# 34 target columns a block instead of 39, two blocks copied out of PSUM at once, and a reordered first stage

**Trace summary.** One profiled execution on the slowest core, in us unless ns is written; L12 is line 12 of the kernel. 1 busy time (PEld: TensorE's weight loads), 2 busy tenths in 40 slices (PEclk: granted clock), 3 DMA queues, 4 the chain that ended last, 5 costly groups with the idle time before them and its releaser, 6 DMA issues. The chain is left out here.

```text
span 2505.4 us, 39223 instructions
## 1 busy us (share of the span) xinstructions
PE 2277.0 (91%) x13967; PEld 1858.2 (74%) x13968; DVE 1655.8 (66%) x3517; ACT 1253.7 (50%) x3207; POOL 769.5 (31%) x848
## 2 busy tenths in 40 slices
PE   4899999979999999888799989999989999987699
PEld 3799999965454545788688988888988898884444
DVE  4899999950000001799689988989999899893200
ACT  2799999940000000788355555555555555553300
POOL 2000000000000000000067777777777777750000
PEclk8899999989999999899899999999999999997799
DMA  4144445478688693655055455455545555440595
GB/s 101 39 146 145 135 116 158 145 224 296 224 323 287 239 315 118 121 117 115 25 159 165 144 161 160 144 157 147 165 139 166 145 158 164 139 141 27 181 302 183
DMA packets 450138, 409.29 MB, mean 163 GB/s; under 512 B 198650, under 2 KB 346980, under 8 KB 449930
## 3 DMA queue, kind: packets, MB, share of 16 engines
q1 hardware_dynamic: 406116, 298.75, 39.4%
q0 software_dynamic: 38656, 106.27, 14.4%
q10 hardware_dynamic: 5158, 1.61, 0.3%
HBM read 275.48 MB, written 110.58 MB: 154 GB/s over the span
## 5 line engine op out<-in xcount | busy, mean ns | idle before, releaser
L1598 POOL DMA_INDIRECT l_kv_rows<-rows_kv,src_i x784 | 741.7, 946 | 267.3 <-issue 232.4
L1052 PE MATMUL psum<-l_dense_in,l_h_rows 128*128 128x512 f32 (+1 forms) x1050 | 419.3, 549 | 15.9 <-DMA l_dense_in<-dense_w 15.9
L1783 PE MATMUL psum<-w_onehot,w_lo_weighted 128*128 128x200 f32 (+5 forms) x1960 | 395.1, 350 | 10.8 <-DVE w_onehot L1682 10.7
L1783 PEld LDWEIGHTS psum<-w_onehot,w_lo_weighted 128*128 128x128 f32 x1960 | 351.5, 200 | 44.9 <-DVE w_onehot L1682 13.8
L712 PE MATMUL psum<-w_onehot,w_lo_weighted 128*128 128x200 f32 (+5 forms) x1960 | 375.0, 338 | 4.6 <-DVE w_onehot L685 4.6
L1682 DVE TENSOR_SCALAR w_onehot<-psum,blk_key 128x200 f32<-128x200 f32 (+5 forms) x980 | 364.0, 414 | 0.0
L712 PEld LDWEIGHTS psum<-w_onehot,w_lo_weighted 128*128 128x128 f32 x1960 | 336.9, 191 | 24.9 <-DVE w_onehot L685 4.7
L1052 PEld LDWEIGHTS psum<-l_dense_in,l_h_rows 128*128 128x128 f32 x1050 | 182.2, 191 | 190.4 <-issue 174.3
L731 ACT ACTIVATE w_lo_weighted<-w_lo,blk_w 128x128 f32<-128x128 bf16 x980 | 312.3, 415 | 10.4 <-DVE w_lo L682 10.1
L1626 ACT ACTIVATE w_lo_weighted<-w_lo,blk_w 128x128 f32<-128x128 bf16 x980 | 307.5, 392 | 0.2 <-DVE w_lo L1676 0.2
L1096 DVE TENSOR_TENSOR l_layer_out<-psum,dinv_bcast 128x512 f32<-128x512 f32 (+1 forms) x21 | 13.1, 624 | 429.2 <-PE psum L1052 414.1
(11 more groups left out here) (278 smaller groups left out, 2839.1 us busy)
## 6 DMA issues: line engine op xcount, KB each, us to landing
l_dense_in<-dense_w SPq DMA_DIRECT2D x120, 1280.0 KB, 6.0
dense_w<-w_columns SPq DMA_DIRECT2D x25, 1600.0 KB
dense_w<-w_columns SPq DMA_DIRECT2D x12, 3200.0 KB, 12.1
counts<-w_count_columns SPq DMA_DIRECT2D x25, 800.0 KB
l_kv_rows<-rows_kv,src_i POOLq DMA_INDIRECT x784
l_q_window<-rows_q SPq DMA_DIRECT2D x196, 32.0 KB
rows_kv<-w_columns SPq DMA_DIRECT2D x5, 640.0 KB, 3.3
l_dense_in<-dense_w SPq DMA_DIRECT2D x20, 132.5 KB, 2.3
```

What stands on the lines that cost most here:

```text
L1052: last = nc.tensor.matmul(ps[i % 4][:, 0:w], HR[:, l % 2, h, :], RG[:, u % RING, h % HS, 0:w], start=(h == 0), stop=(h == NB - 1 and not o ...
L1598: pool.indirect_dma_start(out=KV[:, k, t, :], out_offset=None, in_=t_kv, in_offset=bass.IndirectOffsetOnAxis(ap=srcI[:, g, t:t + 1], axis= ...
L1783: last = nc.tensor.matmul(B_PS[j % 2][:, a:a + n], BLW[:, j % SL, t, :], BOH[:, j % SL, o:o + n], start=(t == 0), stop=(t == TB - 1), skip ...
```

**Starting point.**

| | before |
| --- | --- |
| time, median of 3 | 2511.75 us (2507.35 to 2512.39) |
| profiled execution: time, span | 2507.13 us, 2505.4 us |
| PE busy, share of the span | 2277.0 us, 91% |
| PE weight loads | 1858.2 us, 74% |
| DVE | 1655.8 us, 66% |
| ACT | 1253.7 us, 50% |
| POOL | 769.5 us, 31% |

**Task.**

```python
def reference(x, src, dst, edge_weight, edge_weight_n2, edge_weight1, ...):
    h = relu(layernorm(x)); x = x + L0(h, ...)   # three GCN convolutions, one normalised adjacency
    h = relu(layernorm(x)); x = x + L1(h, ...)   # attention: exp(clip(leaky_relu([h[src], h[dst]] @ ka)))
    h = relu(layernorm(x)); x = x + L2(h, ...)   # eight-head attention, batch norms, feed-forward
    h = relu(layernorm(x)); x = x + L3(h, ...)   # sum over edges of h[src] * norm * exp(-lam * dt)
    return x
# L0, for each of its three layers: out = segment_sum(norm[:, None] * (h @ W)[row], col) + b
```

**Change tried.** The windows of the five tiles shrink from 39 targets in all to 34. In the build, two neighbouring blocks share a pair of PSUM banks, and ACT copies both out with one instruction; the float32 product has two such pairs, the count product one, and the degree sums move to two other banks. ACT scales two blocks and then copies a pair, counts first. In the first stage the loads of x come first on ACT's queue, the layer norm of x runs ahead of the blocks' transposes with its ReLU on ACT, the loads of the rows of the edge list wait for the blocks' gathers, ACT makes all copies of the blocks out of PSUM and sums the coverage.

```diff
-WIN = [(0, 8), (2, 9), (5, 11), (9, 7), (12, 4)]
+WIN = [(0, 6), (2, 9), (6, 9), (9, 7), (13, 3)]
...
-        def centre(name, HT, SQ, RS):
+        def centre(name, HT, SQ, RS, by_act=False):
...
                     nc.scalar.activation(chunk(SQ, c), ps[c][:, 0:CH], ACT.Square).then_inc(sqd, 1)
+                    if by_act:
+                        nc.scalar.activation(chunk(HT, c), ps[c][:, 0:CH], ACT.Relu).then_inc(pos, 1)
...
-                for c in range(NC):
+                for c in () if by_act else range(NC):
...
# first stage: SyncE
+                    sp.wait_ge(blk_g[3], 32)
                     full, most = (NR - 1) * GE, (NR - 2) * GE
...
# first stage: ScalarE
+                    for a, z in ((0, NB // 2), (NB // 2, NB - 1)):
+                        act.dma_start(xrows[:, a:z, :], ...).then_inc(x_ld, 16)
+                    act.wait_ge(made, at["pad_x"])
+                    act.dma_start(xrows[0:N - (NB - 1) * P, NB - 1, :], ...).then_inc(x_ld, 16)
                     with nc.allow_non_contiguous_dma(reason="vectors of one value a partition"):
...
-                    act.wait_ge(made, at["pad_x"])
...
+                    act.wait_ge(made, at["eps"])
+                    c_act(act)
                     act.wait_ge(lsteps, 2)
...
-                    copies(act, nc.scalar.copy, t_act, range(0, n_blk, 2))
-                    c_act(act)
+                    copies(act, nc.scalar.copy, t_act, range(8))
+                    for i, a in enumerate((cov, cov2)):
+                        act.wait_ge(csteps, 8 + i)
+                        nc.scalar.activation(a[:], a[:], ACT.Copy, accum_out=cov_a[:, i:i + 1]).then_inc(cov_s, 1)
+                    copies(act, nc.scalar.copy, t_act, range(8, n_blk))
...
# first stage: VectorE
-                    V.tensor_tensor(cov[:], cov[:], cov2[:], ALU.subtract).then_inc(csteps, 1)
-                    dve.wait_ge(csteps, 10)
-                    V.tensor_reduce(covs[:], cov[:].rearrange("p h e -> p (h e)"), AX_X, ALU.add).then_inc(csteps, 1)
-                    copies(dve, V.tensor_copy, t_dve, range(1, n_blk, 2))
+                    c_dve(dve)
+                    dve.wait_ge(cov_s, 2)
+                    V.tensor_tensor(covs[:], cov_a[:, 0:1], cov_a[:, 1:2], ALU.subtract).then_inc(csteps, 1)
...
-                    c_dve(dve)
...
# first stage: TensorE
+                    pe.wait_ge(x_cp, -(-NB // 4))
+                    pe.wait_ge(srch, 3)
+                    pe.wait_ge(wx, 1)
+                    c_pe(pe)
+
                     def turn(i):
...
-                    c_pe(pe)
                     for i in range(n_blk, len(groups)):
...
# build
-                DEG_PS = [ps[4], ps[5]]
+                DEG_PS = [ps[6], ps[7]]
...
-                A_PS = [ps[0], ps[1]]
-                C_PS = [ps[2], ps[3]]
+                A_PS = [big_ps[:, 0:2, 0:BLK * NB], big_ps[:, 2:4, 0:BLK * NB]]
+                C_PS = big_ps[:, 4:6, 0:BLK * NB]
+                PAIRS = NBK // 2
...
+                    def banks_free(pe, c):
+                        if c == 2:
+                            pe.wait_ge(s_ev, PAIRS - 1)
+                        if c == 4:
+                            pe.wait_ge(s_ev, PAIRS)
+                            pe.wait_ge(s_cev, PAIRS)
...
-                            if j >= 2:
-                                pe.wait_ge(s_ev, j - 1)
+                            if p >= 2:
+                                pe.wait_ge(s_ev, p - 1)
                             for t, o, a, n in cols(j):
-                                last = nc.tensor.matmul(A_PS[q][:, a:a + n], LW[:, k, t, :], OH[:, k, o:o + n],
+                                last = nc.tensor.matmul(A_PS[p % 2][:, j % 2, a:a + n], LW[:, k, t, :], OH[:, k, o:o + n],
                                                         start=(t == 0), stop=(t == TB - 1), skip_group_check=True)
                             if counting:
-                                if j >= 2:
-                                    pe.wait_ge(s_cev, j - 1)
+                                if p >= 1:
+                                    pe.wait_ge(s_cev, p)
...
-                                    last = nc.tensor.matmul(C_PS[q][:, a:a + n], LB[:, k, t, :], ohb[:, o:o + n, 1],
+                                    last = nc.tensor.matmul(C_PS[:, j % 2, a:a + n], LB[:, k, t, :], ohb[:, o:o + n, 1],
...
                             act.wait_ge(s_lb, j + 1)
+                            if j >= SL:
+                                act.wait_ge(s_mm, j - SL + 1)
...
-                        for j in range(NBK):
-                            q, g, b = j % 2, j // 16, j // 8
-                            if j + AHEAD < NBK:
-                                weigh(j + AHEAD)
-                            act.wait_ge(s_mm, j + 1)
+                        for p in range(PAIRS):
+                            j = 2 * p
+                            g, b = j // 16, j // 8
+                            for i in range(j + AHEAD, min(j + AHEAD + 2, NBK)):
+                                weigh(i)
+                            act.wait_ge(s_mm, j + 2)
...
-                            nc.scalar.copy(AS[:, g % 2, :, at:at + BLK], A_PS[q][:, 0:BLK * NB].rearrange("p (d h) -> p h d", h=NB)).then_inc(s_ev, 1)
...
-                                nc.scalar.copy(CS[:, b % 2, :, at:at + BLK], C_PS[q][:, 0:BLK * NB].rearrange("p (d h) -> p h d", h=NB)).then_inc(s_cev, 1)
+                                nc.scalar.copy(CS[:, b % 2, :, at:at + 2 * BLK].rearrange("p h (two d) -> p h two d", two=2),
+                                               C_PS.rearrange("p two (d h) -> p h two d", h=NB)).then_inc(s_cev, 1)
...
+                            nc.scalar.copy(AS[:, g % 2, :, at:at + 2 * BLK].rearrange("p h (two d) -> p h two d", two=2),
+                                           A_PS[p % 2].rearrange("p two (d h) -> p h two d", h=NB)).then_inc(s_ev, 1)
```

More of the change, by code:

```diff
@@ L236, in gnn @@
             cov, cov2 = sb("covered", [HB, 2, CAP]), sb("covered2", [HB, 2, CAP])
-            covs = sb("covered_sum", [HB, 1])
+            covs, cov_a = sb("covered_sum", [HB, 1]), sb("covered_sums", [HB, 2])
             miss = sb("uncovered", [P, 2])
@@ L252, in gnn @@
             blk_g = [sem(f"block_{n}_gathered") for n in ("dst", "src", "w", "n")]
-            csteps, cexp, cov_pe = sem("block_rows_steps"), sem("block_decay"), sem("coverage_summed")
+            csteps, cexp, cov_s, cov_pe = sem("block_rows_steps"), sem("block_decay"), sem("coverage_rows"), sem("coverage_summed")
             rsteps, lsteps = sem("row_steps"), sem("lam_steps")
@@ L260, in gnn @@
             k1T = sb("k1_turned", [P, P])
-            c_pe, c_act, c_dve, _, _ = centre("ln0", H0T, xrows.rearrange("p b d -> p (b d)"), RS0)
+            c_pe, c_act, c_dve, _, _ = centre("ln0", H0T, xrows.rearrange("p b d -> p (b d)"), RS0, by_act=True)
             def rows_group(r, a, h):
@@ L277, in gnn, with copied @@
                        rows_group(r_dst, rel, 0), rows_group(r_dst, rel, 1)]
+            def copied(i):
+                if i < n_blk:
+                    return t_act, i + 1
+                return (t_dve, (i - n_blk) // 2 + 1) if i % 2 else (t_act, n_blk + (i - n_blk) // 2 + 1)
             ready = [(blk_g[2], 32), (csteps, 6), (csteps, 5), (csteps, 2), (csteps, 7), (rows_ld, 144), (rsteps, 2), (rsteps, 6)]
@@ L357, in _ @@
                 def _(act):
+                    for a, z in ((0, NB // 2), (NB // 2, NB - 1)):
+                        act.dma_start(xrows[:, a:z, :], x[a * P:z * P, :].rearrange("(b p) d -> p b d", p=P)).then_inc(x_ld, 16)
+                    act.wait_ge(made, at["pad_x"])
+                    act.dma_start(xrows[0:N - (NB - 1) * P, NB - 1, :], x[(NB - 1) * P:N, :]).then_inc(x_ld, 16)
                     with nc.allow_non_contiguous_dma(reason="vectors of one value a partition"):
@@ L363, in _ @@
                             act.dma_start(vec[:, i:i + 1], v_.rearrange("(p o) -> p o", o=1)).then_inc(v_ld, 16)
-                    act.wait_ge(made, at["pad_x"])
-                    for a, z in ((0, NB // 2), (NB // 2, NB - 1)):
-                        act.dma_start(xrows[:, a:z, :], x[a * P:z * P, :].rearrange("(b p) d -> p b d", p=P)).then_inc(x_ld, 16)
-                    act.dma_start(xrows[0:N - (NB - 1) * P, NB - 1, :], x[(NB - 1) * P:N, :]).then_inc(x_ld, 16)
                     for i, b in enumerate(range(0, NB, 4)):
@@ L428, in _ @@
                     V.tensor_tensor(v(cov2), v(c_dl), wide(whi), ALU.is_ge).then_inc(csteps, 1)
-                    dve.wait_ge(csteps, 9)
-                    V.tensor_tensor(cov[:], cov[:], cov2[:], ALU.subtract).then_inc(csteps, 1)
-                    dve.wait_ge(csteps, 10)
-                    V.tensor_reduce(covs[:], cov[:].rearrange("p h e -> p (h e)"), AX_X, ALU.add).then_inc(csteps, 1)
-                    copies(dve, V.tensor_copy, t_dve, range(1, n_blk, 2))
+                    c_dve(dve)
```

(49 more changed lines are left out.)

**Predicted.** The prediction took ACT to pace the build, PE and DVE close behind, and POOL's gathers the attention stage. Build 31, first stage 18 and attention 2 us off 2512 gave 2461 us, range 2443 to 2483.

**Outcome.**

| | before | after |
| --- | --- | --- |
| time, median | 2508.41 us (8 runs, 2504.53 to 2512.39) | 2472.84 us (7 runs, 2467.36 to 2476.11) |
| profiled execution: time, span | 2507.13, 2505.4 us | 2472.53, 2470.8 us |

The account below looks back on a forecast made before the run.

Parts of the forecast that it names:

- the value of an ACT instruction: Dense-matrix build: one ACT instruction fewer a block is worth 0.18 us, taking the pace from 2.27 to about 2.09 us.
- that the windows give the build nothing: Dense-matrix build: narrower windows take 13% of the columns from PE's two products, but nothing from ACT, which paces it.
- the 31 forecast: Dense-matrix build: 36 us from ACT's faster pace, taken as 31 since engines now wait for each other in pairs.
- The first stage: Before the build: layer norm moves into the gathers' wait, coverage sums and copies leave DVE; 18 us gained.
- The attention stage: Attention: POOL's gathers set the pace, 10.0 us for a group's eight, so narrower windows give only 2 us.
- The way to a slower kernel: Build: count banks and slots make PE wait for copies, 0.4 us a block, about 2572 us; slower had chance 0.04.
- the general path: Whole kernel: an edge outside a narrower window would send it down a far slower path; size not priced.

**Why the prediction was right in its sign and too large in its size.**

The prediction was 2461 us with a range of 2443 to 2483; the kernel took 2472.84, 35.6 us less than before where 51 were forecast.

**The main cause.** The change gained 35.6 us from two stages. The reordered first stage alone made the kernel 18.5 us faster (2488.93 against 2507.46); the narrower windows and double copies took the time from there to 2472.84, 16.1 us less. They made the build 18.9 us shorter (450.1 to 431.2 us), and they work together. Before, TensorE was the limit, at 2.27 us a block, and ACT stood right behind it with 2.23 us. With double copies and the old windows the build stayed at 449.7 us. With the new windows and single copies it fell to 441.2 us, where ACT stopped it. Only with both did it reach 431.2 us, at ACT's new 2.175 us a block. That ACT is the limit there was shown twice: a constant scale in its scalings (which leaves the edge weights out) and a count copy cut to 32 columns (which leaves most counts out) both took the pace from 2.18 to 2.036 us, where PE and DVE are full.

**The step that failed: the value of an ACT instruction.** The prediction took the fixed cost of an instruction from the busy times of two kinds, a 400-column copy out of PSUM (498 ns) and a 128-column scaling out of SBUF with a per-partition scale (319 ns). The two are not alike measured either: 319 is the scalings' joint busy time over their number, with their overlap taken out (their mean duration was 417), while the copies stand singly and 498 is a full duration. The slope between them came out at 0.66 ns a column, the fixed part at 0.235 us, and one instruction fewer a block at 0.18 us. The copies by themselves, from start to start, are 0.07 us for 32 columns, 0.38 for 400 and 0.71 for 800: about 0.83 ns a column and 0.04 to 0.05 us fixed. A merged pair of copies saves 0.05 us, and ACT got 0.05 us a block faster, not 0.18. With a constant scale a scaling went from 0.293 to 0.20 us, so 0.09 us of it is the scale operand, which the prediction counted as a fixed cost of every instruction. The Trainium skill ("ScalarE: Activation LUTs", What ACT_TABLE_LOAD costs) gives an ACTIVATE 186 ns plus 0.833 ns a column, about 93 ns more for each per-partition operand, and an overlap of about 93 ns between neighbours. By that, an estimate, a scaling holds the engine 293 ns, 200 with a constant scale, and a merged copy saves 93 ns; the traces agree on the first two (293 and 200) and have 40 to 50 ns for the third.

**The second failed step: that the windows give the build nothing.** The prediction named ACT as the pace and PE as close behind. PE was in front: in the middle of the build it was busy 100% of the time, ACT 99%, and double copies under the old windows, which took ACT to 97%, left the build as it was. The narrower windows cut PE's time for a block without a degree sum from 2.19 to 1.97 us. They are worth 8.7 us of build alone and 18.5 us beside the double copies (449.7 to 431.2).
The two errors went opposite ways: 0.05 us in each of 196 blocks would have been 10 us, and the build gave 19 of the 31 forecast.

**The first stage** was forecast at 18 us. Alone it gave 18.5 us of time. In the traces the build began 20 to 24 us earlier than the 79.0 us of before: seven executions with this first stage began the build at 54.7 to 55.1 us (three) or 58.8 to 59.3 us (four). The layer norm did leave the path from the keys to the rows, and the keys came earlier as well, by 10.6 us in the changed kernel's trace. It is not always hidden, though: ACT took the exponential of the edge weights after the norm's square root, at 34.1 us in the four late executions and at 30.2 to 31.0 in the three early ones, and in the late ones DVE waited 6.3 to 6.5 us for it. The parts of the reordering were not tried one by one, so how the 18.5 us divide between the layer norm, the coverage sums and the copies isn't shown.

**The attention stage** was forecast to gain 2 us, as POOL's gathers set its pace. It gained nothing: from the first gather to the last it took 980.3 us before and 982.5 after, and 980.0 to 985.3 us in the six other kernels with the new first stage. The gathers' row of the changed kernel is nearly that of before, which had 741.7 us busy and 267.3 idle:

```profile
L1614 POOL DMA_INDIRECT l_kv_rows<-rows_kv,src_i x784 | 741.9, 946 | 269.3 <-issue 227.6
```

**The other 8.6 us.** The stages behind the build took 1976.3 us before and 1984.9 after. The seven executions with the reordered first stage fall into two groups: the three that began the build at 54.7 to 55.1 us took 1984.9 to 1988.3 us behind it, the four that began it at 58.8 to 59.3 us took 1977.3 to 1981.2. So what an execution won by the 4 us earlier start it lost again behind the build, and the 24.3 us read from the changed kernel's trace overstate what the first stage gives; with the first stage alone the time fell by 18.5 us. Why the two go together is open, and no run was made for it. The times of one kernel lie within 3 to 10 us of each other.

**The way to a slower kernel**, waits on the single pair of count banks and on the slots, did not come. PE waited 14.5 us for the copies of the counts in the whole build, at most 0.3 us at a time and while ACT was the limit; with the same banks a constant scale brought the pace to 2.036 us, and a fourth slot changed nothing (431.1 us). No edge fell outside the narrower windows, or the general path would have shown in the stages.

**What to carry to other kernels.**

Where two engines are both above 98%, price a change as the lower of two limits: a cut on one alone may give nothing (0.2 us for the double copies under the old windows), and both together more than their sum. Take the cost of merging instructions from starts of that same instruction at two sizes; busy means overlap, and two kinds of instruction do not lie on one line. And independent work that stands alone on the path, as the layer norm's 15.6 us did, is worth moving into a wait for a gather; look whether an engine that it uses, here ACT, is then late for what the gather brings.

**What the runs showed of the hardware.**

- ACT's copies out of PSUM cost 0.04 to 0.05 us and about 0.83 ns a column whether they read one bank or two: 0.07 us for 32 columns, 0.38 for 400, 0.71 for 800. A scaling of 128 columns out of SBUF cost 0.20 us with a constant scale and 0.293 with a scale for each partition.
- The duration of an ACT record grows when the engine is saturated, without the work growing: the 800-column copy shows 1.09 us in the changed kernel and 0.82 us with the constant scale, with the same 0.71 us from start to start. A scaling shows a mean of 660 ns there and 417 ns before, at 293 ns each.
- The layer norm's first product (16 matmuls from about 17 us on) took 5.64 us in three executions with the new first stage and 7.5 to 8.2 us in four, and the block keys were ready at 41.3 to 41.7 us in the three and at 45.5 to 45.9 us in the four; the build began as much later. The difference goes with TensorE's clock. In the kernel before, these matmuls started 0.67 us apart at a granted clock of 0.50 (1.2 GHz) until 53.0 us, and 0.34 us apart at 1.00 (2.4 GHz) from there on. In the three early executions they started 0.34 us apart throughout, and the trace's records of a clock of 1.00 begin at 12.6 to 17.3 us, before the product. In the four late ones they started 0.67 us apart until the first such record, at 21.3 to 22.6 us, and 0.34 us after it. A stretch with no record is printed as 1.00, so there the starts tell the level and the printed clock doesn't. In all seven, TensorE had turned x just before, in 25 transposes from 9.8 to 10.0 us on with a pause of about 1 us in the middle; why the clock rose at different times was not tried. The rows show it by the number of PE's instructions: first two stretches of the kernel before, then the same stretch of the changed kernel (early) and of one with four slots for the build's one-hots instead of three (late), where the printed 1.00 holds no record:

```profile
50.00:53.00 3.00, 3.00 (x5) 1.68 (x6) 2.46 (x3) 0.50 (x1) 0.00 (x0) 0.50 0.00 0
53.00:57.00 4.00, 4.00 (x15) 2.25 (x13) 2.87 (x5) 3.02 (x6) 0.00 (x0) 1.00 0.02 4
```

```profile
17.00:21.00 4.00, 4.00 (x14) 2.25 (x13) 1.27 (x5) 3.50 (x10) 1.97 (x3) 1.00 0.18 50
17.00:21.00 4.00, 3.50 (x6) 1.84 (x7) 1.30 (x5) 1.78 (x6) 1.93 (x3) 1.00 0.17 60
```
